# Three output normalisations on GpSimd in twelve pieces, and new orders of the engines

## The edit

GpSimd gets a function that normalises one tile of 128 columns of an output; the outputs of graphs 11, 12 and 13 are made by twelve such calls, and ScalarE's calls for them and GpSimd's three calls of `shift` go. Besides this the lists of all engines are in another order from about graph 8 or 9 on; in them no other call is added or removed except the counts and places of `spin`. The core of it (GpSimd's end, TensorE's end, ScalarE's end, VectorE's end):

```diff
+            def normalize_out_tile(b, s):
+                g = attention(b)
+                if s == 0:
+                    pool.wait_ge(out_made, b)
+                    pool.wait_ge(y2_made, b + 1)
+                    pool.wait_ge(rstd_made[1], b + 1)
+                    pool.wait_ge(stored[b % 2], 16 * (b // 2))
+                last = nc.gpsimd.tensor_scalar(g.out_nat[:, s, :], g.y2[:, s, :], g.mv[:, 1, s, 0:1],
+                                               g.rstd[:, 1, s:s + 1], ALU.subtract, ALU.mult)
+                if s == NT - 1:
+                    last.then_inc(out_made, 1)
...
             low_h(15, 1)
-            shift(11, 1)
-            divide_x1(13)
+            normalize_out_tile(11, 0)
+            normalize_out_tile(11, 1)
+            normalize_out_tile(11, 2)
             products(14)
             root(14, 0)
+            divide_x1(13)
+            shift(14, 0)
+            normalize_out_tile(11, 3)
             root(12, 1)
-            shift(14, 0)
-            shift(12, 1)
+            normalize_out_tile(12, 0)
+            normalize_out_tile(12, 1)
+            normalize_out_tile(12, 2)
+            root(15, 0)
             add_elu(13)
-            root(15, 0)
+            normalize_out_tile(12, 3)
+            root(13, 1)
+            normalize_out_tile(13, 0)
+            normalize_out_tile(13, 1)
+            normalize_out_tile(13, 2)
             add_elu(14)
-            root(13, 1)
-            shift(13, 1)
             root(14, 1)
+            normalize_out_tile(13, 3)
             root_half(0)
             root_half(1)
...
             hidden_n(15, 2)
+            turn_h3(14)
             hidden_r(15, 2)
+            message_r(15, 2)
+            message_n(15, 2)
             hidden_z(15, 2)
-            turn_h3(14)
-            message_r(15, 2)
             message_z(15, 2)
-            message_n(15, 2)
+            spin(p_agg, 18)
+            spread_s1(14)
             attend(13)
-            spread_s1(14)
+            turn_h3(15)
             times_w(13)
-            spin(p_hn, 14)
             times_w_last()
-            turn_h3(15)
-            spin(p_hn, 10)
+            spin(p_hn, 16)
+            spread_s1(15)
             attend_tile(14, 0)
-            spin(p_hn, 4)
-            spread_s1(15)
             attend_tile(14, 1)
             attend_tile(14, 2)
             attend_tile(14, 3)
+            spin(p_in[0], 5)
             times_w(14)
...
-            normalize_out(11)
...
-            normalize_out(12)
...
             elu_min_half(0)
+            elu_exponent_half(0)
             elu_min_half(1)
-            elu_exponent_half(0)
             elu_exponent_half(1)
-            normalize_out(13)
...
             make_elu_half(0)
+            add_elu_half(0)
             make_elu_half(1)
-            add_elu_half(0)
+            stats_half(0)
             add_elu_half(1)
-            stats_half(0)
+            moments_half(0)
             stats_half(1)
-            moments_half(0)
             moments_half(1)
```

More of the change, by code:

```diff
@@ L350, in _ @@
             load_x(12)
+            load_adj(13)
             load_xT(13)
+            load_x(13)
+            load_xT(14)
             load_x_res(11)
-            load_adj(13)
-            load_x(13)
             load_adjT(10)
-            load_xT(14)
+            load_adj(14)
+            load_x(14)
             load_x_res(12)
-            load_x(14)
+            load_adj(15)
+            store(7)
+            load_x(15)
             load_adjT(11)
             load_adjT(12)
-            load_x(15)
-            load_adj(14)
-            store(7)
             load_xT(15)
-            load_adj(15)
+            load_x_res(13)
             load_adjT(13)
-            load_x_res(13)
+            store(8)
+            store(9)
             load_x_res(14)
-            store(8)
             load_adjT(14)
+            store(10)
+            load_last_xT()
             load_adjT(15)
-            load_last_xT()
-            store(9)
-            store(10)
             store(11)
@@ L515, in _ @@
             low_h(10, 1)
+            products(9)
             divide_x1(8)
-            products(9)
+            low_xT(12)
             low_h(11, 0)
+            low_x(12)
+            root(7, 1)
             root(9, 0)
[L520 to L523, removed]
             low_h(11, 1)
             low_x(13)
-            add_elu(8)
-            root(7, 1)
+            low_xT(13)
             shift(7, 1)
@@ L530, in _ @@
             low_h(12, 0)
-            low_x(14)
+            shift(9, 0)
+            add_elu(8)
             divide_x1(9)
+            low_xT(14)
             root(10, 0)
             shift(10, 0)
-            low_xT(14)
             low_h(12, 1)
-            products(11)
+            low_x(14)
+            add_elu(9)
             low_h(13, 0)
             root(8, 1)
-            low_x(15)
+            shift(8, 1)
             divide_x1(10)
-            low_xT(15)
-            shift(8, 1)
             root(11, 0)
             shift(11, 0)
-            add_elu(9)
+            products(11)
+            low_x(15)
+            low_xT(15)
+            root(9, 1)
+            add_elu(10)
             low_h(13, 1)
-            add_elu(10)
             root(12, 0)
+            shift(9, 1)
             shift(12, 0)
-            root(9, 1)
             products(12)
@@ L916, in _ @@
             message_n(9, 2)
-            spread_s1(8)
             message_z(9, 2)
             aggregate(10, 1)
+            spread_s1(8)
             hidden_r(10, 1)
             hidden_n(10, 1)
-            hidden_z(10, 1)
             message_r(10, 1)
             message_n(10, 1)
+            hidden_z(10, 1)
+            hidden_n(11, 0)
             message_z(10, 1)
             aggregate(11, 0)
-            hidden_n(11, 0)
             hidden_z(11, 0)
             hidden_r(11, 0)
+            turn_h(10, 1)
+            message_n(11, 0)
+            message_r(11, 0)
             message_z(11, 0)
-            turn_h(10, 1)
-            message_r(11, 0)
-            message_n(11, 0)
+            turn_h3(9)
+            aggregate(10, 2)
+            hidden_z(10, 2)
             hidden_n(10, 2)
-            aggregate(10, 2)
-            turn_h3(9)
             hidden_r(10, 2)
-            hidden_z(10, 2)
+            message_n(10, 2)
             message_r(10, 2)
+            message_z(10, 2)
+            turn_h(11, 0)
             attend(8)
[L941 to L944, removed]
             aggregate(11, 1)
+            hidden_z(11, 1)
             hidden_r(11, 1)
             hidden_n(11, 1)
-            hidden_z(11, 1)
             message_r(11, 1)
             message_n(11, 1)
-            spread_s1(9)
[L952 to L960, removed]
+            message_z(11, 1)
+            aggregate(12, 0)
+            times_w(8)
+            hidden_z(12, 0)
+            hidden_r(12, 0)
+            hidden_n(12, 0)
+            message_r(12, 0)
+            turn_h(11, 1)
+            message_n(12, 0)
+            message_z(12, 0)
+            spread_s1(9)
+            hidden_n(11, 2)
             turn_h3(10)
-            hidden_n(11, 2)
             aggregate(11, 2)
+            hidden_z(11, 2)
             hidden_r(11, 2)
-            hidden_z(11, 2)
             turn_h(12, 0)
@@ L981, in _ @@
             message_r(13, 0)
+            hidden_z(13, 0)
+            turn_h(12, 1)
+            times_w(9)
             message_n(13, 0)
-            turn_h(12, 1)
-            hidden_z(13, 0)
-            times_w(9)
+            hidden_n(12, 2)
             message_z(13, 0)
             turn_h3(11)
+            spread_s1(10)
             aggregate(12, 2)
-            hidden_n(12, 2)
+            hidden_z(12, 2)
             turn_h(13, 0)
-            hidden_z(12, 2)
-            spread_s1(10)
             hidden_r(12, 2)
@@ L1008, in _ @@
             hidden_r(14, 0)
+            times_w(10)
+            message_r(14, 0)
             turn_h(13, 1)
-            message_r(14, 0)
-            times_w(10)
+            hidden_n(14, 0)
+            message_n(14, 0)
             message_z(14, 0)
-            turn_h3(12)
-            message_n(14, 0)
+            spread_s1(11)
             aggregate(13, 2)
-            spread_s1(11)
+            hidden_r(13, 2)
             hidden_n(13, 2)
             hidden_z(13, 2)
-            hidden_r(13, 2)
+            turn_h3(12)
+            message_r(13, 2)
             message_z(13, 2)
-            message_r(13, 2)
+            message_n(13, 2)
             aggregate(15, 0)
-            message_n(13, 2)
+            hidden_r(15, 0)
+            turn_h(14, 0)
             hidden_n(15, 0)
-            hidden_r(15, 0)
             hidden_z(15, 0)
-            turn_h(14, 0)
             message_r(15, 0)
             message_n(15, 0)
+            aggregate(14, 1)
+            message_z(15, 0)
             attend(11)
-            message_z(15, 0)
+            hidden_r(14, 1)
+            turn_h3(13)
             hidden_n(14, 1)
+            message_r(14, 1)
```

(261 more changed lines are left out.)

217 lines of the change are left out of this document (95 added, 122 removed).

## What the kernel has to compute

```python
A = (adj != 0).astype(x.dtype)                 # 16 x 512 x 512
h = x
for i in range(3):
    m = einsum('bnd,de->bne', h, weight[i])
    aggr = einsum('bst,bsd->btd', A, m)
    h = gru_cell(aggr, h, w_ih, w_hh, b_ih, b_hh)    # r, z: sigmoid, n: tanh
x = layernorm(x + h)
h = einsum('bnf,fo->bno', x, W)
e = leaky_relu((h @ a1)[:, :, None] + (h @ a2)[:, None, :], 0.2)
att = softmax(where(adj > 0, e, -9e15), axis=1)
out = layernorm(x + elu(einsum('bij,bjo->bio', att, h)))
```

## Where the time went without the edit

| what | value |
|---|---|
| median of 3 runs | 424.87 us (424.28 to 425.23) |
| profiled execution, its own time | 424.63 us |
| its span in the trace | 422.8 us |
| PE busy | 406.9 us (96%) |
| DVE busy | 381.8 us (90%) |
| ACT busy | 352.7 us (83%) |
| POOL busy | 218.4 us (52%) |
| chain that ended last | PE 85%, DVE 7%, ACT 2%, DMA 2%, POOL 1% |

### One profiled run, no edit

How to read it: one execution, slowest core, us unless ns; L and a number is a source line. 1 busy time by engine, 2 the same in 40 slices (tenths; PEclk the granted TensorE clock), 3 DMA queues, 4 the chain that set the end, 5 groups by cost and what they waited for, 6 DMA issues and landing times.

```text
span 422.8 us, 6824 instructions
## 1 busy us (share of the span) xinstructions
PE 406.9 (96%) x1876; PEld 311.8 (74%) x1876; DVE 381.8 (90%) x868; ACT 352.7 (83%) x700; POOL 218.4 (52%) x241
## 2 busy tenths in 40 slices
PE   6998999999999999999999999999998999999992
PEld 6676877787868778787868777778876686867771
DVE  2679898999999999999999997899989899989896
ACT  3575779798989899898989988669898799999993
POOL 3242362619466491937558291565446655165615
PEclk9999999999999999999999999999999999999998
DMA  8564234216043151606234171123460340204002
GB/s 249 196 246 136 95 145 149 101 50 239 36 170 130 50 225 50 250 25 223 77 105 173 46 275 50 58 106 149 142 246 0 115 159 3 99 2 173 28 25 74
DMA packets 15300, 51.49 MB, mean 122 GB/s; under 512 B 1824, under 2 KB 2720, under 8 KB 11296
## 3 DMA queue, kind: packets, MB, share of 16 engines
q1 hardware_dynamic: 14400, 50.34, 33.3%
q10 hardware_dynamic: 864, 0.73, 0.5%
HBM read 46.86 MB, written 4.19 MB: 121 GB/s over the span
## 4 chain that ended last, share of the span: by engine, by line
PE 85%; DVE 7%; DMA 2%; ACT 2%; issue 2%; POOL 1%; ACTq 0%; POOLq 0%; DVEq 0%
PE p_agg L644 18%; PE p_gat L758 11%; PE p_r_nat L587 5%; PE p_z L587 5%; PE p_z L588 5%; PE p_z L589 5%; PE p_r_nat L588 5%; PE p_r_nat L589 5%; PE p_r_nat L703 4%; PE p_gat L794 3%; PE p_hn L587 2%; PE p_hn L589 2%; PE p_hn L588 2%; PE p_in L587 2%; PE p_in L589 2%; PE p_in L588 2%
## 5 line engine op out<-in xcount | busy, mean ns | idle before, releaser
L644 PE MATMUL p_agg<-edge,nat_lo 128*128 128x512 f32 x188 | 74.6, 397 | 1.2 <-issue 1.2
L644 PE MATMUL p_agg<-edge,nat_hi 128*128 128x512 f32 x188 | 73.6, 391 | 0.0
L463 POOL TENSOR_TENSOR hT_lo<-hT,hT_hi 128x512 fp32r<-128x512 f32 x32 | 43.9, 1371 | 51.9 <-ACT hT_hi L1153 51.9
L438 POOL TENSOR_TENSOR x_div<-x,inv_sum 128x512 f32<-128x512 f32 x14 | 15.5, 1107 | 89.9 <-DVE inv_sum L1750 78.5
L758 PE MATMUL p_gat<-prob,x_div 128*128 128x512 f32 x112 | 50.3, 592 | 0.0
L1732 DVE CUSTOM_DVE_ANT_0 prob<-prob,off 128x512 f32<-128x512 f32 x64 | 48.7, 769 | 1.2 <-ACT prob L1186 1.1
L1192 ACT ACTIVATE prob<-prob,neg_max 128x512 f32<-128x512 f32 x64 | 46.2, 729 | 0.0
L644 PEld LDWEIGHTS p_agg<-edge,nat_lo 128*128 128x128 f32 x188 | 35.3, 188 | 9.4 <-issue 1.9
L1123 ACT ACTIVATE agg_hi<-p_agg 128x512 fp32r<-128x512 f32 x48 | 28.9, 601 | 15.0 <-PE p_agg L644 11.4
L428 POOL TENSOR_TENSOR prod<-y,wa_mid 128x1024 f32<-128x1024 f32 x15 | 35.9, 2394 | 10.4 <-DVE y L1685 10.4
L1149 ACT ACTIVATE p_in<-p_in,cols 128x512 f32<-128x512 f32 x48 | 32.0, 666 | 11.1 <-DVE p_in L1650 11.0
(11 more groups left out here) (156 smaller groups left out, 1156.0 us busy)
## 6 DMA issues: line engine op xcount, KB each, us to landing
adjT_in<-in_adjT SPq DMA_DIRECT2D x16, 1024.0 KB, 5.6
adj_in<-in_adj SPq DMA_DIRECT2D x15, 1024.0 KB, 4.9
x_nat<-in_x SPq DMA_DIRECT2D x16, 256.0 KB, 2.6
hT<-in_xT SPq DMA_DIRECT2D x16, 256.0 KB, 2.6
x_res<-in_x SPq DMA_DIRECT2D x15, 256.0 KB, 5.1
out<-out_nat SPq DMA_DIRECT2D x15, 256.0 KB, 4.1
adj_in<-in_adj SPq DMA_DIRECT2D x4, 256.0 KB, 7.2
w_all<-in_weights ACTq DMA_DIRECT2D x2, 192.0 KB, 5.6
```

Source lines behind the costliest of these rows:

```text
L463: nc.gpsimd.tensor_tensor(hT_lo[g % RING][:, :], hT[g % RING][(k + 1) % 2][:, :], hT_hi[g % RING][:, :].bitcast(f32), ALU.subtract).then_i ...
L644: last = nc.tensor.matmul(p_agg[:, :], part[g % RING][:, s * D:(s + 1) * D], edge[g % RING][:, s, :], start=(s == 0 and part is nat_lo), s ...
```

## On the chip

About level: a run takes 0.31% more time than it did.

The kernel became slower: 426.22 us (median of 22 runs, 425.39 to 428.06) against 424.88 us (22 runs of the kernel before beside them), a ratio of 1.0031 with a 95% interval of 1.0023 to 1.0038.

A forecast was written before the change was run, and what follows sets the result against it. TensorE was taken to bound the kernel up to about 392 us, then a serial tail of some 30 us. Gains of 1.0 (bulk) and 0.3 us (end), nothing sure from dummies, made about 1.3 us: 423.6 us, range 421.4 to 425.8.

The forecast's parts named there:

- The new order takes back a 1.3 us wait in the bulk, about 1 us of it net.: TensorE's bulk: the new order can take back the 1.3 us wait before the transposes, about 1 us net.
- The dummies nearly cancel against the earlier transpose of graph 15: Tail: 18 and 16 dummies (about 4.0, 3.6 us) offset the earlier transpose; leaky(15) 1.4 us earlier to 0.1 later.
- A piece costs 0.3 to 0.6 us, in GpSimd's idle time.: GpSimd: each of twelve normalisation pieces takes 0.3 to 0.6 us in idle time, estimated from 0.26 us plus a start.
- its strongest way to the other side: GpSimd pieces of 1+ us and dummies hold tail work, 1 us bulk wait: about 427 us; slower by over 0.2%: 0.23.
- Taking the normalisations from ScalarE is worth nearly nothing.: ScalarE: of three 1.65 us normalisations removed, the one at 403.50 us lay in a gap, so its removal gains nearly nothing.
- Interleaving the two halves at the end gains 0.3 us.: Kernel's end: the last root starts earlier, gaining about 0.3 us of its 0.70 us before VectorE's own work limits.

## Afterwards

### Why the prediction was wrong

The prediction was 423.6 us (421.4 to 425.8), faster; measured were 426.22 us, slower by 0.31%. **The main cause of the loss is the new tail, where two limits stand one close behind the other: dummy matmuls that run on after the inputs of the real work behind them are ready, and pieces on GpSimd ahead of roots (the power of -1/2 of the variance that a normalisation needs).** From the last gate product of graph 15 to VectorE's last instruction the kernel took 30.13 us instead of 28.91. With 12 and 11 dummies instead of 18 and 16 alone this tail was 29.54 us and the ratio to the kernel before 1.0013 instead of 1.0031; with the pieces returned to ScalarE alone 29.66 us and 1.0022; with both 28.16 us and 0.9997; with both, and one small shift of GpSimd put behind the last low part (the low half of a split state, which TensorE waits for) instead of ahead of it, 28.16 us and 0.9977. With the pieces gone, the cut of the dummies took 1.50 us off the tail; with them there, 0.59, since the pieces held what came next. Which of the two is the greater depends on which is cut first. All other new orders of the change were in that last kernel, and it is about 1 us faster than the kernel before: they do not cost, and together with the recounted dummies they gain.

- *"The new order takes back a 1.3 us wait in the bulk, about 1 us of it net."* Wrong: 1.0 of the forecast's 1.3 us. The wait went (0.0 us in the group after), but the bulk, the 150 us up to the last gate product of graph 15, took 150.20 us instead of 150.28. TensorE stood idle 1.70 us in it before and 1.51 after: the new order has waits elsewhere, such as 0.72 us before a product of the hidden state of graph 15. A wait in a group is what one instruction met, not what the stretch would give back.

- *"The dummies nearly cancel against the earlier transpose of graph 15; its leaky (ScalarE's leaky ReLU on its scores) comes between 1.4 us earlier and 0.1 us later; nothing sure from the dummies."* This step failed, and with it the sign. The profiled execution of after was 0.56 us ahead already before the changed part. With that taken off, the transpose of graph 15 did come 1.5 us earlier (398.99 us against 401.03), but its leaky came 0.4 us later (405.94 us against 406.09, only 0.15 ahead). The prediction saw both groups of dummies and gave them their right lengths (4.0 and 3.6 us; the trace has 4.02 and 3.57), then set them off against the gain. But they were not set off: the scores of graph 14 were ready at 393.77 us while their transposes followed the dummies at 395.28, and those of graph 15 at 404.27 against 405.46. Nor did the loss end at the leaky: the attention of graph 14, all eight products of it, stands behind the second group of dummies in the new order; before, two of the eight stood ahead of the scores, 11.96 us behind the last gate product, and the other six came at 14.15. In the new order the first product came 14.6 us behind it with 18 and 16 dummies, with or without pieces on GpSimd; with 12 and 11 it came at 13.95 with the pieces and 13.03 without. GpSimd's addition of graph 14's ELU output, which the end of the kernel waits for, came 1.0 us later than before, most of the 1.22 us. The test that was missing is whether the dummies end before the input of what follows is ready; those that last longer are time in the chain.

- *"A piece costs 0.3 to 0.6 us, in GpSimd's idle time."* Wrong in size: the twelve pieces took 0.915 us each on the mean (0.79 to 1.33). A quarter of the time of a product over 512 columns was no estimate of a piece over 128: the product took 1.04 us over all 512, hardly more than one piece. (They are different operations; how much of a piece is a fixed start no run here shows.) Four pieces, 3.7 us, replace 1.65 us of ScalarE. Wrong in place, too, as "in its idle time": the last piece of graph 13 stands ahead of the last two roots, and taking the pieces away shortened the tail by 0.47 us. And as soon as the dummies were cut, three pieces of graph 12 (4.03 us) held the root of graph 15 by 2.0 us; with that root moved ahead of them the tail fell from 29.54 to 28.79 us. This is much of what the prediction named as its strongest way to the other side (pieces of 1 us or more that hold the root of graph 15 or the last roots, dummies that hold attention, about 427 us); only its 1 us wait in the bulk did not come. Its sum is loose, though: the forecast of 423.6 us with three such pieces and that wait makes 427.6.

- *"Taking the normalisations from ScalarE is worth nearly nothing."* Right for this change. ScalarE's waits before the leaky of graphs 14 and 15 were 2.49 and 1.53 us after it, and the fastest kernel (fewer dummies, the pieces back on ScalarE, one shift later) has all three outputs on ScalarE again. It rests on the long dummies, however: in that kernel the output of graph 12, 1.64 us from 404.03 us on, runs straight into the leaky of graph 15 at 405.56, whose transposes had begun at 404.08. The chain that ended last goes elsewhere there, through graph 14.

- *"Interleaving the two halves at the end gains 0.3 us."* Right, but hidden in after by the piece ahead of the last roots: there VectorE still waited 0.35 us for the second root. With the pieces back on ScalarE alone the wait was gone and VectorE's last two tiles followed at once; from GpSimd's addition for graph 14 to the end it then took 7.28 us, against 7.52 before.

The Trainium skill, "GPSIMD Engine Reference", section 4.1 (Engine selection), puts elementwise work on a tile on VectorE rather than GpSimd, and calls one-input operations there roughly line-rate. The trace agrees with the first: VectorE did the four tiles of graph 14's output in 1.11 us, GpSimd took 3.7 us for four pieces. It does not bear out the second at this size: a piece took at least 0.79 us, a tile on VectorE 0.28.

What stays open: how the 1.0 us that the last kernel is faster than before divides among the new orders. Its trace puts 0.5 us ahead of GpSimd's addition for graph 14 and 0.2 behind it. And without any dummies the new tail was not tried; the kernel with the old tail behind the new bulk (428.49 us) shows what an idle TensorE costs there: 2.10 us idle, then a granted clock of 0.68 on the mean of 5 us, part of it at 1.2 GHz, and eight matmuls in 5.35 instead of 3.59 us, which suggests that some filling is needed.

### What to carry to other kernels

Fill a wait with dummies only up to the time at which the input of the next real instruction is ready, and read that time from the trace of the kernel in which they stand: dummies in the chain of waits ahead of an instruction whose releaser had long ended are time lost. When such a limit is cut, ask at once who comes next; here each of two edits alone took half a microsecond off the tail and both took two, because one hid behind the other. And a wait that a new order removes is a gain only if no other wait in the same stretch takes its place: compare the idle time of the whole stretch. Before comparing two traces whose times differ by less than 1%, find one instruction ahead of the changed part in both and count from it.

### What the runs showed of the hardware

GpSimd and VectorE held each other up, which was not expected. In the kernel after, GpSimd's addition over four columns takes 0.20 us at 29 of its 31 places and took 1.09 us when it began while VectorE turned the adjacency of graph 15 into its mask (L1742); it ended 0.06 us after VectorE did. The other way round, VectorE's first tile of the division of graph 14 (L1762) took 1.07 us instead of the 0.28 of later ones, and ended 0.08 us after GpSimd's addition over 512 columns (L460). Timelines of both engines, after:

```profile
401.58 1.19 DVE L1742 TENSOR_SCALAR off<-adjT_in 128x2048 bf16<-128x2048 int32 x1
...
404.19 1.07 DVE L1762 TENSOR_SCALAR x_div<-x,inv_sum 128x128 f32<-128x128 f32 x1
...
407.28 0.28 DVE L1762 TENSOR_SCALAR x_div<-x,inv_sum 128x128 f32<-128x128 f32 x1
...
401.74 1.09 POOL L399 TENSOR_TENSOR var_eps<-mv,eps 128x4 f32<-128x4 f32 x1 [1.12 <-DVE mv L1720]
...
403.91 1.27 POOL L460 TENSOR_TENSOR y<-elu,x 128x512 f32<-128x512 f32 x1
```

In the kernel with fewer dummies three pieces that met the same mask operation took 4.03 us instead of 2.94. In the fastest kernel both places of the timelines above stand in the chain that ended last:

```profile
401.52 1.09 POOL var_eps L399
...
404.03 1.00 DVE x_div L1758
```

The Trainium skill, "GPSIMD Engine Reference", section 1 (Specifications), has GpSimd's SBUF interfaces shared with VectorE, with contention where VectorE's instruction is in a two-port mode or has two SBUF inputs. The trace agrees with a sharing of some kind, with 0.8 to 1.1 us lost at each of these places, and no run here isolates the reason. Work moved to GpSimd can thus cost more than its undisturbed duration: 1.1 us more for those three pieces.
